# A decoder's first self attention: one more group of probabilities turned by TensorE, and its instruction lists ordered anew

**Profile.** The page is one execution under the profiler, slowest core; times in us unless marked ns, Lnnn a source line. Parts: engine busy times, 40 slices in busy tenths (PEclk is TensorE's granted clock), DMA queues, the critical chain, the costliest instruction groups (busy, mean ns, idle before and its releaser), DMA issues.

```text
span 950.6 us, 21267 instructions
## 1 busy us (share of the span) xinstructions
PE 895.0 (94%) x6504; PEld 464.5 (49%) x6504; DVE 781.8 (82%) x2090; ACT 632.8 (67%) x1787; POOL 663.3 (70%) x689
## 2 busy tenths in 40 slices
...
GB/s 357 184 179 159 180 174 171 213 176 121 97 89 133 118 130 121 124 116 127 122 122 123 126 108 130 106 137 124 122 121 124 157 135 158 157 155 119 141 135 144
DMA packets 384303, 136.32 MB, mean 143 GB/s; under 512 B 369760, under 2 KB 370400, under 8 KB 381792
## 3 DMA queue, kind: packets, MB, share of 16 engines
q1 hardware_dynamic: 384224, 135.39, 71.0%
...
## 4 chain that ended last, share of the span: by engine, by line
PE 75%; DVE 7%; ACT 5%; DMA 5%; issue 3%; POOL 3%; SPq 2%; DVEq 0%; ACTq 0%
PE bank L199 70%; PE bank L763 2%; ACT big L867 2%; DMA big<-big 2%; PE bank L223 1%; DMA small<-small 1%; POOL big L705 1%; PE bank L758 1%; DVE z L973 1%; DMA stage<-in_weights 1%; DVE st L1716 1%; DMA small<-in_ctx 1%; SPq L658 1%; SPq L653 1%; DMA hT<-cT_lo 0%
## 5 line engine op out<-in xcount | busy, mean ns | idle before, releaser
L199 PE MATMUL bank<-w_hi,hT 128*128 128x512 f16 (+2 forms) x1024 | 315.5, 370 | 6.2 <-DMA hT<-cT_lo 2.3
L199 PE MATMUL bank<-w_lo,hT 128*128 128x512 bf16 (+2 forms) x512 | 188.3, 370 | 0.0
L199 PE MATMUL bank<-w_hi,small 128*128 128x512 f16 x512 | 164.0, 382 | 4.9 <-DVE small L1644 4.9
L1470 POOL TENSOR_TENSOR small<-small,mhalf 128x4 f32<-128x4 f32 x64 | 64.8, 1012 | 128.3 <-DVE small L1018 128.3
L199 PEld LDWEIGHTS bank<-w_hi,hT 128*128 128x128 f16 (+1 forms) x1024 | 100.4, 99 | 108.2 <-issue 10.4
L1571 ACT ACTIVATE small<-small 128x128 f32<-128x128 f32 x256 | 98.8, 389 | 0.7 <-DVE small L1632 0.7
L199 PE MATMUL bank<-w_lo,small 128*128 128x512 bf16 x256 | 97.7, 382 | 0.0
L1486 POOL TENSOR_TENSOR w_lo<-stage,w_hi 128x512 bf16<-128x512 f32 x64 | 84.8, 1326 | 0.4 <-ACT w_hi L1607 0.4
L867 ACT ACTIVATE big<-bank,small 128x128 f32<-128x128 f32 x256 | 72.5, 386 | 16.8 <-DVE small L973 15.9
L199 PEld LDWEIGHTS bank<-w_hi,small 128*128 128x128 f16 x512 | 50.3, 98 | 67.0 <-DVE small L1644 6.4
L199 PE MATMUL bank<-small,big 128*128 128x17 f16 (+2 forms) x960 | 77.8, 213 | 4.7 <-DMA big<-big 2.2
(11 more groups left out here) (209 smaller groups left out, 2155.2 us busy)
## 6 DMA issues: line engine op xcount, KB each, us to landing
...
big<-big SPq DMA_TRANSPOSE x128, 3.3
...
small<-small SPq DMA_TRANSPOSE x104, 3.2
...
```

What stands on the lines that cost most here:

```text
L199: last = nc.tensor.matmul(out, lhs(a, c), rhs(b, c), start=start and n == 0, stop=stop and n == 3 * chunks - 1)
L1470: nc.gpsimd.tensor_tensor(rq, ve, chip.mhalf[:, 0:4], ALU.pow).then_inc(root.sem, 1)
```

**Old kernel.**

- median of three runs: 953.95 us (951.44 to 954.35)
- profiled execution, its own time: 952.36 us
- span of the profile, mean granted TensorE clock: 950.6 us, 0.978
- busy: TensorE, VectorE, GpSimd, ScalarE: 895.0, 781.8, 663.3, 632.8 us
- DMA share of all 16 engines, queue of the program: 71.0%
- fill, loop, bridge up to the cross attention's unbroken products: to about 81, 81 to 155, 155 to 187 us

**Computes.**

```python
qkv = jnp.clip(jnp.einsum('bsd,ed->bse', hidden_states, Wqkv), -8.0, 8.0)
q, k, v = jnp.split(qkv, [D_MODEL, 2 * D_MODEL], axis=-1)
q, k = _layer_norm(q, q_ln_w, q_ln_b), _layer_norm(k, k_ln_w, k_ln_b)
...
scores = jnp.einsum('bqhd,bkhd->bhqk', q, k) * scale + slopes * rel        # causal
probs = jax.nn.softmax(scores, axis=-1)
out = jnp.einsum('bhqk,bkhd->bqhd', probs, v).reshape(B, S, D_MODEL)
return jnp.einsum('bsd,ed->bse', out, Wout)
```

**Patch.** Group 3's probabilities take group 7's way, through the one bank that group 7 used; one transposes when the other's halves have been taken. All lists of fill, loop and bridge are written anew, for all engines; the counts of semaphores follow. The core of the diff, with of the long lists what differs in kind:

```diff
@@ self_attention
     kbank = chip.psum[5]
-    A, T, O = chip.psum[0:2], chip.psum[4:4 + min(2, len(by_pe))], chip.psum[6:8]
+    A, T, O = chip.psum[0:2], chip.psum[4:5] if first else chip.psum[4:6], chip.psum[6:8]
...
     def bank_of(g, b):
-        return T[0 if ends(b) else by_pe.index(g) % 2]
+        return T[0 if first or ends(b) else by_pe.index(g) % 2]
 
     def bank_free(eng, g, b):
 
         i = by_pe.index(g)
+        if first:
+            count = b * len(by_pe) + i
+            if not isinstance(count, int) or count > 0:
+                eng.wait_ge(*p_taken.at(count))
+            return
...
@@ SELF_ORDER, layer 0
     "tensor": """
-        +v_1 p_turn_7 +scores_2 +scores_3 +v_2 +v_3 +++q_0 pv_4 pv_5 +++q_1 +++q_2 pv_6 pv_7 +scores_4 +scores_5
-        +++k_0 +++q_3 +++k_1 +++k_2 +scores_6 +scores_7 +++k_3 +pv_0 +pv_1 out_0 out_1 out_2 out_3 ++scores_0 +pv_2
-        ++scores_1 ++v_0 +pv_3
+        p_turn_7 +v_1 +v_2 +scores_2 +scores_3 +++q_0 +++q_1 pv_4 +v_3 pv_5 pv_6 pv_7 +++q_2 +++q_3 +scores_4 +scores_5
+        +++k_0 +++k_1 +++k_2 +scores_6 +p_turn_3 +++k_3 +scores_7 +pv_0 +pv_1 out_0 out_1 out_2 out_3 ++scores_0
+        ++scores_1 +pv_2 ++v_0 +pv_3
     """,
...
     "gpsimd": """
-        v_lo_0 +q_lo_1 ++q_root_0 p_lo_4 p_lo_5 p_lo_6 +k_lo_1 ++k_root_0 v_lo_1 ++q_lo_0 +p_lo_0 o_lo_0 +p_lo_1
-        +p_lo_2 weight_lo_0 o_lo_1 ++k_lo_0 +p_lo_3
+        v_lo_0 +q_lo_1 +k_lo_1 ++q_root_0 p_lo_4 p_lo_5 p_lo_6 ++q_lo_0 v_lo_1 weight_lo_0 ++k_root_0 +p_lo_0 +p_lo_1
+        o_lo_0 o_lo_1 +p_lo_2 ++k_lo_0
     """,
...
@@ FILL_ORDER
     "sync": """
-        x_load_0_0 ident_load_0_0 mat_load_0_0 mat_load_0_1 x_load_0_1 ctx_load_0_0 rows_load_0_0 table_load_0_0
...
+        x_load_0_0 x_load_0_1 ident_load_0_0 mat_load_0_0 mat_load_0_1 rows_load_0_0 table_load_0_0 mat_load_0_2
...
@@ BRIDGE_ORDER
     "tensor": """
-        p_turn_7_5 scores_2_6 scores_3_6 pv_4_5 pv_5_5 pv_6_5 pv_7_5 scores_4_6 v_1_6 scores_5_6 v_2_6 scores_6_6
-        v_3_6 scores_7_6 out_0_5 out_1_5 out_2_5 pv_0_6 pv_1_6 scores_0_7 out_3_5 scores_1_7 scores_2_7 p_turn_7_6
-        pv_2_6 scores_3_7 v_0_7 pv_3_6 v_1_7 v_2_7 v_3_7 pv_4_6 scores_4_7 scores_5_7 pv_5_6 pv_6_6 pv_7_6 scores_6_7
-        scores_7_7 pv_0_7 pv_1_7 pv_2_7 p_turn_7_7 pv_3_7 value_0_0 key_0_0 key_1_0 out_0_6 out_1_6 out_2_6 out_3_6
...
+        p_turn_7_5 scores_2_6 pv_4_5 scores_3_6 v_1_6 v_2_6 pv_5_5 pv_6_5 pv_7_5 scores_4_6 scores_5_6 scores_6_6
+        scores_7_6 v_3_6 p_turn_3_6 out_0_5 out_1_5 out_2_5 pv_0_6 pv_1_6 out_3_5 scores_0_7 scores_1_7 p_turn_7_6
+        pv_2_6 pv_3_6 scores_2_7 v_0_7 pv_4_6 scores_3_7 scores_4_7 v_1_7 scores_5_7 v_2_7 pv_5_6 pv_6_6 pv_7_6
+        p_turn_3_7 v_3_7 scores_6_7 scores_7_7 pv_0_7 pv_1_7 pv_2_7 pv_3_7 p_turn_7_7 key_0_0 key_1_0 value_0_0 key_0_1
...
     "scalar": """
...
-        norm_hi_0_0 k_hi_1_7 v_hi_1_6 p_hi_6_6 exp_7_6 q_hi_1_7 exp_0_7 exp_1_7 value_weight_hi_0_0
-        value_weight_hi_1_0 exp_2_7 value_weight_hi_2_0 p_hi_7_6 p_hi_0_7 exp_3_7 value_weight_hi_3_0 v_hi_0_7
...
+        p_hi_4_6 exp_6_6 exp_7_6 v_hi_1_6 norm_hi_0_0 p_hi_6_6 exp_0_7 exp_1_7 p_hi_7_6 p_hi_0_7 exp_2_7 exp_3_7
+        p_hi_2_7 exp_4_7 exp_5_7 p_hi_3_7 p_hi_4_7 v_hi_0_7 o_hi_0_6 exp_6_7 exp_7_7 p_hi_6_7 p_hi_7_7 o_hi_1_6
+        value_weight_hi_0_0 value_weight_hi_1_0 value_weight_hi_2_0 value_weight_hi_3_0 key_take_0_0 key_take_1_0
...
```

More of the change, by code:

```diff
@@ L104 @@
     ("ctx_in1", 16), ("q_turned0", 128), ("k_turned0", 128), ("k_turned1", 128), ("q_turned1", 128),
[1 row of a table removed]
[1 row of a table added]
     ("keys_rows_ready", 32), ("got_mask", 16), ("keys_z_turned", 128), ("keys_k_turned0", 128),
     ("keys_k_turned1", 128), ("half", 1), ("first_rooted", 8), ("mat_lo_pool", 8), ("ctx_lo", 8), ("prepared_pool", 3),
-    ("q_rstd", 8), ("k_rstd", 8), ("q_lo", 16), ("k_lo", 16), ("p_lo", 56), ("v_ready", 16), ("o_lo", 16),
+    ("q_rstd", 8), ("k_rstd", 8), ("q_lo", 16), ("k_lo", 16), ("p_lo", 48), ("v_ready", 16), ("o_lo", 16),
     ("background_done", 8), ("keys_z_root", 8), ("keys_w_lo_pool", 4), ("keys_z_lo", 8), ("keys_root", 16),
     ("keys_k_lo", 16), ("keys_x_done", 8), ("first_turned", 8), ("q_done", 8), ("k_done", 8), ("s_done", 64),
-    ("v_done", 8), ("pv_done", 64), ("p_in_bank", 8), ("out_done", 8), ("keys_v_done0", 8), ("keys_k_done", 16),
+    ("v_done", 8), ("pv_done", 64), ("p_in_bank", 16), ("out_done", 8), ("keys_v_done0", 8), ("keys_k_done", 16),
     ("keys_v_done1", 8), ("mat_hi", 16), ("first_hi", 8), ("ctx_hi", 8), ("q_hi", 16), ("k_hi", 16), ("exped", 64),
@@ L117 @@
     ("q_normed", 8), ("k_scaled", 8), ("k_normed", 8), ("maxed", 64), ("v_clipped", 8), ("p_hi_dve", 16),
-    ("summed", 16), ("o_taken", 16), ("p_taken", 8), ("x_added", 8), ("keys_z_stats", 16), ("keys_z_var", 8),
+    ("summed", 16), ("o_taken", 16), ("p_taken", 16), ("x_added", 8), ("keys_z_stats", 16), ("keys_z_var", 8),
     ("keys_z_ready", 8), ("keys_w_lo_dve", 4), ("keys_row_made", 1), ("keys_squares", 16), ("keys_var", 16),
@@ L269 @@
     "tensor": """
-        +v_1 p_turn_7 +scores_2 +scores_3 +v_2 +v_3 +++q_0 pv_4 pv_5 +++q_1 +++q_2 pv_6 pv_7 +scores_4 +scores_5
-        +++k_0 +++q_3 +++k_1 +++k_2 +scores_6 +scores_7 +++k_3 +pv_0 +pv_1 out_0 out_1 out_2 out_3 ++scores_0 +pv_2
-        ++scores_1 ++v_0 +pv_3
+        p_turn_7 +v_1 +v_2 +scores_2 +scores_3 +++q_0 +++q_1 pv_4 +v_3 pv_5 pv_6 pv_7 +++q_2 +++q_3 +scores_4 +scores_5
+        +++k_0 +++k_1 +++k_2 +scores_6 +p_turn_3 +++k_3 +scores_7 +pv_0 +pv_1 out_0 out_1 out_2 out_3 ++scores_0
+        ++scores_1 +pv_2 ++v_0 +pv_3
     """,
     "vector": """
-        +max_5 +v_clip_0 +++q_clip_0 +++q_stat_0 +max_6 +p_hi_5 +max_7 +++k_clip_0 +++q_norm_0 x_add_0 ++max_0 ++max_1
-        +++k_stat_0 +o_take_0 ++max_2 ++p_hi_1 ++max_3 +p_lo_7 +++k_norm_0 +o_take_1 ++max_4
+        +v_clip_0 +++q_clip_0 +max_5 +++q_stat_0 +p_hi_5 +max_6 +max_7 +++q_norm_0 +p_lo_3 +++k_clip_0 x_add_0 ++max_0
+        ++max_1 +++k_stat_0 +o_take_0 ++max_2 +p_lo_7 ++max_3 ++p_hi_1 +++k_norm_0 +o_take_1 ++max_4
     """,
     "scalar": """
-        +p_hi_2 ++q_hi_1 ++k_hi_0 o_hi_1 +p_hi_3 +exp_4 +v_hi_0 +exp_5 +p_hi_4 ++k_hi_1 +exp_6 +v_hi_1 +exp_7
-        +weight_hi_0 +++q_hi_0 +p_hi_6 ++exp_0 ++exp_1 +p_hi_7 ++p_hi_0 +o_hi_0 ++exp_2 ++exp_3
+        +p_hi_2 ++k_hi_0 o_hi_1 ++q_hi_1 ++k_hi_1 +exp_4 +v_hi_0 +v_hi_1 +exp_5 +p_hi_3 +p_hi_4 +exp_6 +weight_hi_0
+        +exp_7 +++q_hi_0 +p_hi_6 ++exp_0 ++exp_1 +p_hi_7 ++p_hi_0 +o_hi_0 ++exp_2 ++exp_3
     """,
     "gpsimd": """
-        v_lo_0 +q_lo_1 ++q_root_0 p_lo_4 p_lo_5 p_lo_6 +k_lo_1 ++k_root_0 v_lo_1 ++q_lo_0 +p_lo_0 o_lo_0 +p_lo_1
-        +p_lo_2 weight_lo_0 o_lo_1 ++k_lo_0 +p_lo_3
+        v_lo_0 +q_lo_1 +k_lo_1 ++q_root_0 p_lo_4 p_lo_5 p_lo_6 ++q_lo_0 v_lo_1 weight_lo_0 ++k_root_0 +p_lo_0 +p_lo_1
+        o_lo_0 o_lo_1 +p_lo_2 ++k_lo_0
     """,
@@ L308 @@
     "tensor": """
[L309 to L313, removed]
@@ L314 @@
-        scores_5_1 row_turn_0_7 k_3_3 scores_6_1 scores_7_1 out_0_0 out_1_0 out_2_0 out_3_0 pv_0_1 scores_0_2 pv_1_1
-        v_0_2 scores_1_2 pv_2_1 pv_3_1
+        row_turn_0_0 row_turn_0_1 q_0_0 q_1_0 q_2_0 q_3_0 k_0_0 k_1_0 k_2_0 k_3_0 row_turn_0_2 q_0_1 q_1_1 q_2_1 q_3_1
+        k_0_1 k_1_1 k_2_1 k_3_1 row_turn_0_3 v_0_0 v_1_0 scores_0_0 scores_1_0 v_2_0 v_3_0 scores_2_0 scores_3_0 k_0_2
+        k_1_2 scores_4_0 q_0_2 q_1_2 row_turn_0_4 k_2_2 k_3_2 scores_5_0 row_turn_0_5 q_2_2 q_3_2 p_turn_3_0 scores_6_0
@@ L316 @@
+        scores_7_0 v_0_1 v_1_1 v_2_1 pv_0_0 pv_1_0 pv_2_0 scores_0_1 scores_1_1 v_3_1 scores_2_1 pv_3_0 p_turn_7_0
+        q_0_3 scores_3_1 q_1_3 pv_4_0 pv_5_0 row_turn_0_6 pv_6_0 pv_7_0 q_2_3 scores_4_1 k_0_3 q_3_3 row_turn_0_7
+        scores_5_1 k_1_3 k_2_3 scores_6_1 k_3_3 p_turn_3_1 out_0_0 out_1_0 pv_0_1 scores_7_1 out_2_0 pv_1_1 pv_2_1
+        out_3_0 pv_3_1 scores_0_2 scores_1_2 v_0_2
     """,
     "vector": """
-        prep_0_0 prep_0_1 row_stats_0_0 row_stats_0_1 row_z_0_0 prep_0_2 row_z_0_1 mat_lo_0_0 row_lo_0_0 mat_lo_2_0
@@ L319 @@
[L319 to L327, removed]
+        prep_0_0 row_stats_0_0 row_stats_0_1 row_z_0_0 row_z_0_1 row_stats_0_2 row_lo_0_0 mat_lo_0_0 mat_lo_2_0
+        row_stats_0_3 mat_lo_0_1 mat_lo_2_1 row_lo_0_1 q_clip_0_0 row_z_0_2 prep_0_1 q_stat_0_0 prep_0_2 row_z_0_3
@@ new lines @@
+        k_clip_0_0 q_norm_0_0 k_stat_0_0 mat_lo_0_2 k_norm_0_0 prep_0_3 row_stats_0_4 row_stats_0_5 mat_lo_2_2
+        row_z_0_4 row_lo_0_2 mat_lo_0_3 q_clip_0_1 k_clip_0_1 k_stat_0_1 q_stat_0_1 max_0_0 max_1_0 k_norm_0_1 max_2_0
+        q_norm_0_1 p_hi_1_0 row_z_0_5 max_3_0 row_lo_0_3 row_stats_0_6 v_clip_0_0 max_4_0 row_lo_0_4 max_5_0
+        row_stats_0_7 row_lo_0_5 mat_lo_2_3 q_clip_0_2 k_clip_0_2 max_6_0 max_7_0 p_lo_3_0 p_hi_5_0 q_stat_0_2 max_0_1
+        k_stat_0_2 max_1_1 q_norm_0_2 max_2_1 o_take_0_0 row_z_0_6 p_lo_7_0 row_z_0_7 k_norm_0_2 p_hi_1_1 o_take_1_0
@@ L328 @@
```

(72 more changed lines are left out.)

73 lines of the change are left out of this document (23 added, 50 removed), and 2 rows, old and new, of the table SPENT.

**After the run.** The kernel needs nearly the same time, 0.43% less.

The changed kernel takes 947.59 us (median of 7 runs, 947.08 to 949.70) against 953.95 us (7 runs). The measured ratio is 0.9957, with a 95% interval of 0.9940 to 0.9975: faster by about 4 us, between 2.4 and 5.7. The two medians lie further apart, 6.4 us, which is more than that interval allows; in two later series of 25 runs each the kernel before had medians of 951.27 and 952.57 us, so the text goes by the ratio. The mean granted clock of the span is 0.979 and was 0.978.

The account below looks back on a forecast made before the run. TensorE was taken to bound the loop, with gains only in fill and bridge. Costs of 1.8, 1.7 and 1.4 us less 8 us of gains gave about -3 us: 950.5 us forecast, range 945 to 957.

Parts of the forecast that it names:

- TensorE bounds the loop: Loop over the middle batches: TensorE busy all 18.39 us of an iteration; four more transposes add 0.44 us each iteration, 1.8 us in all.
- The same transposes of the other four batches: Outside the loop: the added TensorE transposes cost up to 1.7 us where TensorE has no gap to put them in.
- A lighter DMA queue: Inside the loop: removing one of twelve DMA transposes per batch saves nothing, though the DMA engines are full (share 1.00).
- The second load of x ahead of the weights: Opening list: 0.5 MB more ahead of the weights that head the chain of waits, up to 1.4 us at 357 GB/s.
- More than half of the 10.6 us of TensorE's gaps: Fill and bridge: moved weight splits and group 3's shorter way cut waits for exponentials and transposed probabilities, saving 6 us.
- Some 2 us by less time at the lower clock: Fill and bridge: with fewer TensorE gaps, some of the time at the lower clock goes, an estimated 2 us.
- The way to a slower end: Fill and bridge: ScalarE and VectorE still pace, gaps only move, 4.9 us of costs remain, giving 959 us; chance of slower 0.22.

**Why the prediction came out, and which step of it missed.**

The prediction was 950.5 us, faster, within 945 to 957 us; the kernel took 947.6 us. The direction and about the size of the forecast gain, 3 us, came out (the traces differ by 3.1 us, the medians by 6.4 us, the ratio says 2.4 to 5.7 us), but the terms are not those forecast. The costs came out smaller and the largest gain much smaller; these misses cancelled, so the size is in part luck.

The main cause, as measured: the fill of the pipeline is 3.3 us shorter, 66.3 us and not 69.6 us, because its chain of waits no longer passes through GpSimd's lower halves and the queue of DMA transposes, and the new lists use that. A shorter fill alone does not pay; it takes group 3's new way and the new order of fill, loop and bridge together. With all the new lists but group 3 by DMA the kernel was slower than before (ratio 1.0038, interval 1.0020 to 1.0057). With group 3 by TensorE but the old order of loop and bridge it was at 1.0011 (0.9987 to 1.0035). With the whole change and only one idle subtraction a batch added to GpSimd it was at 1.0005 (0.9978 to 1.0033), and with only one idle transpose a batch added to the DMA queue at 0.9994 (0.9967 to 1.0021), against 0.9957 (0.9940 to 0.9975) for the change. The last of these intervals overlaps the change's. The changed kernel was not timed again in the two series of these runs, so its ratio comes from another series than theirs.

What the traces say of the stages, one execution of each, in us; behind the first query product of the cross attention all do the same work:

| | fill | loop | bridge | behind it |
|---|---|---|---|---|
| kernel before | 69.6 | 75.0 | 62.8 | 735.2 |
| changed kernel | 66.3 | 75.9 | 62.4 | 735.3 |
| all new lists, group 3 by DMA | 67.3 | 76.0 | 66.8 | 733.0 |
| new fill lists alone | 68.2 | 77.8 | 63.8 | 734.9 |
| two steps of VectorE's old fill exchanged | 68.7 | 75.2 | 63.2 | 734.0 |
| change and an idle subtraction on GpSimd | 68.0 | 76.4 | 62.0 | 737.6 |
| change and an idle transpose in the queue | 66.0 | 75.9 | 68.2 | 735.3 |
| group 3 by TensorE, new fill, old loop and bridge | 64.9 | 79.6 | 61.8 | 729.7 |

The last column spreads over 7.9 us, more than the gain, though the work there is the same: a time of the whole kernel judges a stage only over many runs. The two idle loads hurt at different places. GpSimd's lengthens the fill (68.0 us; 64.9, 66.0 and 66.3 us in the three traces of the same fill lists without it), and there partly through VectorE, whose split of weights took 1.58 us beside the idle subtraction and 0.68 us without; with 1.7 us lost up to the first query product, that trace keeps half of the gain. The queue's is seen in the bridge (68.2 us), but in the trace of a run of 954.78 us, where the median is 951.36 us. How the gain splits between GpSimd and the queue is not settled.

Point by point:

- TensorE bounds the loop, and each of its four iterations grows by the 0.44 us of a transpose. Right in kind, a little small: the period grew by 0.53 us, from 18.39 to 18.92 us. The whole loop grew by 0.9 us and not 1.8 us, since it began at full clock, where before it spent 77.2 to 80.6 us at half clock.
- The same transposes of the other four batches cost up to 1.7 us. Not seen as a loss: fill and bridge hold two batches' transposes each and are 3.3 and 0.5 us shorter all the same, so the term can't be read apart.
- A lighter DMA queue buys nothing inside the loop. Right: with a spare transpose back in the queue the loop took the same 75.9 us.
- The second load of x ahead of the weights costs up to 1.4 us. Mis-sized: the weights landed at 8.89 us instead of 8.13 us, 0.8 us later, TensorE's first product with them came at 11.11 us instead of 10.65 us, and the third turn of rows already at 17.4 us instead of 23.1 us, since VectorE's new list makes those rows earlier.
- More than half of the 10.6 us of TensorE's gaps, in 24 to 48 and 143 to 190 us, goes away, an estimate of 6 us. This is the step that failed. In the same stretches TensorE is still idle for 9.3 us (2.43, 2.81 and 4.05 us), 1.3 us less; six products are missing from the changed kernel's trace there, so it may be up to 2.6 us more (an estimate, at 0.43 us each, their spacing at half clock), still not half. Nor were the gaps all of the kind named: the longest of the bridge, 1.38 us, which was put among waits for exponentials and probabilities, ended with the landing of the last batch's transposed keys (landed at 167.59 us, product at 167.68 us). That one went, and the changed kernel's longest in the bridge is 2.19 us, a wait for an exponential (at 157.86 us). A part of the fill's gain came from where the prediction did not look, the opening and the wait of 1.59 us at 75.6 us with the half clock behind it. An estimate from the weights that TensorE had loaded, each priced at the spacing of its products at full clock, puts the changed kernel ahead by 1.3 us of work at 25 us, 3.7 at 50, 0.9 at 65 and 3.3 at the start of the loop.
- Some 2 us by less time at the lower clock. Of the right size, but not clear of noise: up to 190 us the mean granted clock rose from 0.93 to 0.94, which over 190 us is about 2 us of full speed (an estimate from two rounded means), and the traces of the other kernels lie anywhere from 0.92 to 0.97.
- The way to a slower end, gaps that only move. The time did not go that way, though most of the gaps did only move. To the parts alone it did happen: the new fill by itself gave 1.0045, and curing the 1.59 us wait by one exchange in VectorE's list gave 0.9991, with a new wait of 1.30 us for a DMA transpose behind it.

That TensorE is the shorter way for one transpose is as the Trainium skill has it (VectorE: DVE Perf Modes, The three transpose paths: 390 ns for a 128x128 bf16 transpose on TensorE and 1309 ns by DMA). This case agrees in kind, with other shapes: four 128x128 float32 blocks held TensorE for 0.44 to 0.47 us, and the DMA transpose of a group's eight blocks of halves took 1.25 to 1.3 us of the queue to issue and 3.3 us to land.
